# Causal attention between two mixture layers: the value products run two query tiles behind the scores in place of one

## The diff under test

The products with the values trail the scores by two tiles. The transposed probabilities get a second buffer of each part, the ring of values one more slot, and the sums and inverses four columns in place of two. `residual` moves with the products. The PSUM bank of the products stays single.

```diff
@@ buffers @@
-    VR = QT + 2
+    VR = QT + 3
...
-        total, inv = sb("total", [P, 2]), sb("inv", [P, 2])
-        pt_hi, pt_lo = sb("pt_hi", [P, QT, P], F32R), sb("pt_lo", [P, QT, P], F32R)
+        total, inv = sb("total", [P, 4]), sb("inv", [P, 4])
+        pt_hi, pt_lo = sb("pt_hi", [P, 2, QT, P], F32R), sb("pt_lo", [P, 2, QT, P], F32R)
@@ ScalarE, exps and pt_high @@
-                need(act, inv_done, g - 1)
+                need(act, inv_done, g - 3)
...
-                                     accum_out=total[:, g % 2:g % 2 + 1]).then_inc(exp_done, 1)
+                                     accum_out=total[:, g % 4:g % 4 + 1]).then_inc(exp_done, 1)
...
-                nc.scalar.activation(pt_hi[:, r * CT:r * CT + k, :].rearrange("p k c -> p (k c)"),
+                nc.scalar.activation(pt_hi[:, g % 2, r * CT:r * CT + k, :].rearrange("p k c -> p (k c)"),
@@ VectorE, pt_low takes pt_lo[:, g % 2, ...] likewise, inverse and residual take column g % 4 @@
...
@@ VectorE, the loop over the steps @@
-                    if g > 1:
-                        residual(g - 2)
+                    if g > 2:
+                        residual(g - 3)
...
-                if g > 0 and (g == STEPS or not early(g + 1)):
-                    residual(g - 1)
+                if g > 1 and (g == STEPS or not early(g + 1)):
+                    residual(g - 2)
+            residual(STEPS - 1)
@@ TensorE, values @@
-                        last = nc.tensor.matmul(pv_ps, p[:, k, :], w[:, slot, :], start=k + m == 0,
+                        last = nc.tensor.matmul(pv_ps, p[:, g % 2, k, :], w[:, slot, :], start=k + m == 0,
...
@@ TensorE, the loop over the steps @@
                 scores(g)
-                if g > 0:
-                    values(g - 1)
+                if g > 1:
+                    values(g - 2)
             prob_transposes(STEPS - 1)
+            values(STEPS - 2)
             values(STEPS - 1)
```

More of the change, by code:

```diff
@@ L994, in pt_low @@
                 blocks = slice(r * CT, r * CT + k)
-                nc.vector.tensor_tensor(pt_lo[:, blocks, :].rearrange("p k c -> p (k c)"), pt_ps[G % 2][:, 0:k * P],
-                                        as_f32(pt_hi[:, blocks, :]).rearrange("p k c -> p (k c)"),
+                nc.vector.tensor_tensor(pt_lo[:, g % 2, blocks, :].rearrange("p k c -> p (k c)"), pt_ps[G % 2][:, 0:k * P],
+                                        as_f32(pt_hi[:, g % 2, blocks, :]).rearrange("p k c -> p (k c)"),
                                         ALU.subtract).then_inc(pt_lo_done, 1)
@@ L1000, in inverse @@
                 dve.wait_ge(exp_done, g + 1)
-                nc.vector.reciprocal(inv[:, g % 2:g % 2 + 1], total[:, g % 2:g % 2 + 1]).then_inc(inv_done, 1)
+                nc.vector.reciprocal(inv[:, g % 4:g % 4 + 1], total[:, g % 4:g % 4 + 1]).then_inc(inv_done, 1)
             def residual(g):
@@ L1005, in residual @@
                 dve.wait_ge(inv_done, g + 1)
-                nc.vector.scalar_tensor_tensor(x[:, g, :], pv_ps, inv[:, g % 2:g % 2 + 1], x[:, g, :],
+                nc.vector.scalar_tensor_tensor(x[:, g, :], pv_ps, inv[:, g % 4:g % 4 + 1], x[:, g, :],
                                                ALU.mult, ALU.add).then_inc(x_done, 1)
```

## The computation

```
x = x + 0.5 * moe(layernorm(x))
x = x + attention(layernorm(x))      # causal, softmax / sqrt(128), 16 query heads on 4 groups, then Z @ proj
x = x + 0.5 * moe(layernorm(x))      # 8 experts of width 96, top 2
```

## Baseline

| | |
|---|---|
| median of 3 runs | 678.63 us (677.39 to 681.45) |
| profiled execution, its own time | 676.83 us |
| its span in the profile | 675.0 us |
| TensorE matmul busy | 648.6 us, 96% |
| TensorE weight loads | 560.8 us, 83% |
| VectorE | 453.3 us, 67% |
| ScalarE | 238.6 us, 35% |
| GpSimd | 111.1 us, 16% |

### Profiler output for the unedited kernel

One profiled execution on the slowest core, in us unless ns is written; L12 is line 12 of the kernel. 1 busy time (PEld: TensorE's weight loads), 2 busy tenths in 40 slices (PEclk: granted clock), 3 DMA queues, 4 the chain that ended last, 5 costly groups with the idle time before them and its releaser, 6 DMA issues. The chain is left out here.

```text
span 675.0 us, 11436 instructions
## 1 busy us (share of the span) xinstructions
PE 648.6 (96%) x4032; PEld 560.8 (83%) x4032; DVE 453.3 (67%) x1294; ACT 238.6 (35%) x513; POOL 111.1 (16%) x187
## 2 busy tenths in 40 slices
PE   3999999999998997999999999989999999999998
PEld 2778978889787897899998997877888878888787
DVE  5786766766657446877777768757675666756553
ACT  3433242332423223444444444433233332333321
POOL 2111010110105403312223212101010110101100
PEclk9999999999999999999999999999999999999999
DMA  7470000000002000000000000000000000000001
GB/s 240 155 222 2 1 0 0 0 0 0 0 0 72 24 1 0 2 1 1 1 1 1 1 1 1 1 1 1 32 1 32 0 31 31 0 32 0 32 1 64
DMA packets 16456, 16.67 MB, mean 25 GB/s; under 512 B 1696, under 2 KB 15904, under 8 KB 16416
## 3 DMA queue, kind: packets, MB, share of 16 engines
q1 hardware_dynamic: 14640, 13.78, 6.4%
q10 hardware_dynamic: 1776, 2.38, 1.0%
HBM read 11.96 MB, written 4.19 MB: 24 GB/s over the span
## 5 line engine op out<-in xcount | busy, mean ns | idle before, releaser
L466 DVE TENSOR_TENSOR moe_gu<-moe_sg,s 128x512 f32<-128x512 f32 x96 | 65.7, 685 | 89.8 <-PE s L566 50.7
L566 PE MATMUL s<-xt_hi,gu_hi 128*128 128x512 f32 x384 | 124.7, 406 | 0.8 <-PEq L776 0.8
L566 PE MATMUL s<-xt_lo,gu_hi 128*128 128x512 f32 x384 | 121.0, 396 | 0.0
L566 PE MATMUL s<-xt_hi,gu_lo 128*128 128x512 f32 x384 | 120.9, 396 | 0.0
L401 ACT ACTIVATE moe_h_hi<-moe_hid 128x512 fp32r<-128x512 f32 x96 | 60.7, 632 | 159.7 <-DVE moe_hid L472 158.8
L590 PE MATMUL q<-dn_hi,moe_h_hi 128*128 128x256 f32 x384 | 109.6, 285 | 1.4 <-DVE moe_h_lo L477 1.2
L590 PE MATMUL q<-dn_hi,moe_h_lo 128*128 128x256 f32 x384 | 107.3, 279 | 0.0
L590 PE MATMUL q<-dn_lo,moe_h_hi 128*128 128x256 f32 x384 | 107.1, 279 | 0.0
L566 PEld LDWEIGHTS s<-xt_lo,gu_hi 128*128 128x128 f32 x384 | 72.3, 188 | 17.7
L566 PEld LDWEIGHTS s<-xt_hi,gu_lo 128*128 128x128 f32 x384 | 72.3, 188 | 17.7
L566 PEld LDWEIGHTS s<-xt_hi,gu_hi 128*128 128x128 f32 x384 | 68.9, 189 | 16.5 <-issue 1.3
(11 more groups left out here) (140 smaller groups left out, 1068.4 us busy)
## 6 DMA issues: line engine op xcount, KB each, us to landing
x<-in_x SPq DMA_DIRECT2D x8, 512.0 KB, 3.6
out<-x SPq DMA_DIRECT2D x7, 512.0 KB, 2.9
moe_raw_gu<-in_wq SPq DMA_DIRECT2D x3, 512.0 KB, 7.6
moe_raw_gu<-in_proj SPq DMA_DIRECT2D x3, 512.0 KB, 5.0
moe_raw_gu<-in_w_gate ACTq DMA_DIRECT2D x2, 384.0 KB, 4.9
moe_raw_gu<-in_w_up ACTq DMA_DIRECT2D x2, 384.0 KB, 6.3
moe_raw_dn<-in_w_down ACTq DMA_DIRECT2D x1, 768.0 KB, 9.3
wq<-in_wq SPq DMA_DIRECT2D x1, 512.0 KB, 3.9
```

Source lines behind the costliest of these rows:

```text
L466: nc.vector.tensor_tensor(gu[:, fb % 2, :], sg[:, fb % 2, :], up_ps[fb % 2], ALU.mult).then_inc(gu_done, 1)
L566: last = nc.tensor.matmul(out, w[a][:, k, block_of], b[:, par, k, :], start=i == 0, stop=i == len(terms) - 1)
```

## A guess before measuring

TensorE was taken to set the attention's pace. Minus 1.2 us outside the tail, plus about 2 in the short tiles, plus 0.2 in the tail gave 679.6 us; predicted 679.3 us, range 676.5 to 682.5.

## Measured

The edit cost 0.8% of the run time.

The changed kernel took 681.91 us (median of 22 runs, 681.12 to 687.32), the kernel before 676.59 us (median of 22, 675.87 to 681.65): ratio 1.008, 95% interval 1.0066 to 1.0095. It is slower by about 5.4 us. The three runs ahead of the change had a median of 678.63 us, 2 us above that of the 22. The profiled execution after has a span of 679.6 us, against 675.0 us.

The account below looks back on a forecast made before the run.

Parts of the forecast that it names:

- no change beyond 1%: Whole kernel: time stays within 1%, chance 0.95; faster by over 1% 0.02, slower by over 1% 0.03.
- how many short steps would stand still: Third to fifth tile: 0.4 us less cover becomes TensorE idle in one or two steps per sequence, 1.6 to 3.2 us.
- 1.2 us outside the tail: Attention before its last step: value products no longer wait for the probabilities' low part, minus 1.2 us.
- The second tile's better cover: Second tile of a sequence: now covered by a long tile's value products, giving back some tenths of a us.
- The tail: Last two tiles: removed 1.07 us wait returns as 0.8 us idle, wait before transposes grows 0.4 us; plus 0.2 us.

## Review

### Why the forecast was right on the verdict and short on the size

**The verdict held, the size was too small.** Forecast were 679.3 us, in a range of 676.5 to 682.5, and no change beyond 1%; measured were 681.91 us, 0.8% slower. Against the kernel before, measured at 676.59 us, the change costs 5.4 us, where the sum of the forecast had given about 1 us. That the measured time lies in the range is in part luck: the forecast started from 678.63 us, the median of three runs, 2 us above the later median. The same sum from 676.59 us would have put the middle near 677.3 us and the top of the range near 680.5 us, below what was measured.

**Main cause.** The value products are the work that TensorE does while the maximum, the bias and the exponential of the tile just scored are made. One tile further behind, the third to sixth tile of each sequence are covered by three products fewer (0.36 us), and these tiles had no cover to spare: TensorE stands still instead. In the second sequence the time from the last product of the scores to the transposes of the probabilities stayed at 2.15 and 2.14 us in the fourth tile, 2.38 and 2.38 us in the fifth, 2.64 and 2.61 us in the sixth, with three products fewer in it. Counted from start to start, the exponentials of these four tiles (2 to 5, counted from 0) in four sequences cost 5.47 us, and all steps together 5.41 us. Three products made twice behind the scores of tiles 3 to 6 of each sequence, 5.8 us of extra TensorE work, cost the changed kernel only 0.6 us in the attention, while they cost the kernel before 4.4 us; in the changed kernel they took back 5.05 us, all that tiles 3 to 6 had lost. Taking the maximum of tiles 2 to 5 over 128 keys alone cut the cost of the change to the attention from 5.5 to 1.7 us, and in those tiles from 5.47 to 1.63 us.

**The term that was too small: how many short steps would stand still.** The forecast saw the right mechanism, 0.4 us less cover in each, named the third to fifth tile for it, and then had it act "in one or two steps of each of four sequences", 1.6 to 3.2 us. It acted in five: tiles 2 to 6, counted from 0, lost 1.30, 1.45, 1.38, 1.34 and 0.88 us over the four sequences, 6.35 us together. For "one or two" the forecast gives no reason. The trace of the kernel before draws no wait in most of these steps, which is easily taken for slack, but the starts say otherwise. In the fourth tile of the second sequence the probabilities' transposes began 0.15 us behind the end of the exponential after the change (323.52, 323.67), where TensorE stood and waited for it, and by the same 0.15 us before (exponential until 323.41, transposes 323.56). There was nothing to spare. In the third and fifth tile TensorE had even stood still before: the short maximum took 1.52 and 1.14 us from the kernel before at these tiles. Such stops are drawn too small. A value product is drawn 0.28 us long but hands over after 0.12 us, so a stop of up to 0.16 us behind one is invisible and a longer one looks 0.16 us shorter. Over the attention the drawn idle time rose by 3.6 us and the busy time by 1.9 us with the same matmuls; both are the same loss. The Trainium skill, "TensorE: Matmul & The Clock Gate", section Step-by-step: what each phase is for, tells that one matmul drains while the next fills; the starts 0.12 us apart under bars of 0.28 us agree.

**The gain that was forecast, 1.2 us outside the tail, did not come where its waits were drawn.** The wait of the value products for the low part vanished from the list (2.3 us before). But in the third tile of each sequence it stood in the same step as a later wait, for the end of VectorE's queue: with 0.33 us of waiting gone and three products fewer, TensorE came to the next transposes earlier and stood 0.51 us for the normalised tile there, and in the second sequence the step became 0.08 us longer. Only in the first sequence, where after the change no residual stands in VectorE's queue at this place, was nothing lost (-0.04 us). A wait removed ahead of a later wait of the same step is no gain. A gain of the same kind came at a place that the forecast had not counted: in the first tile of the second to fourth sequence the low part had held the value products by 0.26 us, hidden under the bar of the product before them. This gave back 0.77 us.

**The second tile's better cover** was forecast at some tenths. It gave back 0.61 us: 0.97 us in three sequences, less 0.36 us in the first, where the second tile has no products behind it any more. The seventh and eighth tile, which the forecast had not counted, lost 1.32 us.

**The tail came out as forecast.** The value products of the last two tiles follow each other on one PSUM bank. The second group started at 449.81, 0.82 us after the first had ended as drawn, held by the residual behind the 1.36 us normalisation. The wait of 1.07 us for the low part that the change removed came back as 0.82 us, the wait before the transposes grew from 0.30 to 0.66 us, and the tail lost 0.1 us where 0.2 were forecast.

**The buffers are innocent.** With all of the new buffers, but the products one tile behind, the kernel took 677.56 us beside 677.49 us (ratio 0.9999, 0.998 to 1.0018).

**What stays open.** With the maximum shortened in tiles 2 to 5, 1.7 us of the cost remain, 0.89 us of them at tile 2. The trace shows TensorE held there by the PSUM banks that VectorE empties, which is again a place with three products fewer, but no run separated this. At tile 2 the short maximum also did more than shorten the chain: it ended a collision of VectorE with GpSimd, told below. The 0.44 us that the eighth tile loses were not looked into by any run.

### What to carry to other kernels

When work is moved later in a software pipeline, ask of every step what it covered where it stood: in a causal attention the lagging product is smaller by one tile in each step, so more lag means less cover just where steps are short. Whether a step has slack is read from starts, from the end of the producer to the start of the consumer, and not from the idle time drawn for a pipelined engine; a wait of zero can mean that the two chains are of equal length. A small addition of work to the suspected place measures the slack directly: free where the engine stands still, paid for where it does not.

### What the hardware showed beside this

The normalisation of a 128x256 tile on VectorE (L952) takes 0.40 us by itself but took 0.72 us in the third tile of a sequence, from 317.26 to 317.98, while GpSimd subtracted the values' low part from 317.10 to 317.83. It did so before the change too (317.15, 0.72 us, with GpSimd from 316.98), and it lies in the chain that TensorE waits for there. With the maximum taken over 128 keys the normalisation comes first, and the loss changes sides: it takes 0.40 us, and GpSimd takes 0.89 us in place of 0.73.

```profile
362.83 0.40 DVE L952 TENSOR_SCALAR att_xn<-x,att_mv,att_rstd 128x256 f32<-128x256 f32 x1
362.93 0.89 POOL L859 TENSOR_TENSOR att_v_lo<-att_v_f,att_v_hi 128x256 fp32r<-128x256 f32 x1 [3.35 <-ACT att_v_hi L891]
```

It is so in the third tile of all four sequences, in both kernels with the short maximum. Their gain in that tile is therefore the 0.26 us by which the maximum is shorter and up to 0.32 us of this. The Trainium skill, "SBUF — State Buffer", section Who interferes with whom, says that a `tensor_scalar` that runs in a two-port mode shares a port pair with GpSimd and that the one that issues second blocks until the first is done. That the second one pays agrees with the times. A full block does not come out of them: 0.15 us after GpSimd's end as drawn the normalisation was done too, although it takes 0.40 us by itself.
